# Graph stack over dense adjacency matrices: neighbouring strips loaded and multiplied in pairs, and four of a batch's sixteen turning steps given to VectorE

## The chip, the cores and the metric

The kernel runs on one core of a Trainium2 chip. The metric is the device time of one execution in microseconds (us), taken as the median of several runs. The engines are called as the profile calls them: PE (TensorE, matmuls and transposes), PEld (its weight loads), DVE (VectorE), ACT (ScalarE), POOL (GpSimd), SP (SyncE, which issues the loads); SBUF is the on-chip memory, PSUM the small memory that PE writes.

## The reference

There are 8 batches, each with x (2048 x 64) and an adjacency matrix A (2048 x 2048, 16 MB in float32). Everything is float32. LN is a layer norm over the 64 channels.

```python
h = relu(LN(x));  K = 0.5 * (A + A.T) * sigmoid(U @ U.T)      # U: 2048 x 16
d = rsqrt(max(K.sum(-1), 1e-12))
x = x + w_scale * (K * d[:, None] * d[None, :]) @ h            # the "K product"
h = relu(LN(x));  x = x + ((A + I) @ h) / (A + I).sum(-1)      # MEAN
h = relu(LN(x));  H = h                                        # CONV0, CONV1, CONV2
for Wm, Ws, b in layers:
    H = A @ (H @ Wm.T) + H @ Ws.T + b                          # relu after the first two
x = x + H
h = relu(LN(x));  x = x + (A @ h) / max(A.sum(-1), 1)          # MESSAGES
```

So a batch needs A once beside its own transpose, to make K, and five more products with A, for which PE wants the transpose of A as the moving operand.

## The kernel before, in words

Each batch goes through two phases, and the second phase of batch b runs beside the first phase of batch b+1.

The **products** (MEAN, CONV0, CONV1, CONV2, MESSAGES) read the whole transposed matrix from SBUF, tile `aT` (16 MB). A product is 16 groups (`("group", b, p, g, m)`, L764 to L790) of four matmuls each, a batch 80 groups. They are the backbone of PE's instruction order.

The **strips** make K and the transpose of the next batch. A strip is 128 rows of A, cut in two halves of 1024 columns; a half is a *unit*, so a batch has 16 strips and 32 units. In the kernel before, units 2i and 2i+1 are the two halves of strip i. Below, a *step* (or run) is a pair of units that are worked on together: 16 steps in a batch. For a unit these instructions are issued:

- SP loads the unit's rows into the ring `nat` (L361, 512 KB, 4 KB rows), and the mirrored block of columns into the ring `col` (L349, 512 KB in pieces of 128 columns, 512 bytes each).
- PE turns the column block with eight 128x128 transposes into PSUM (L702). ACT copies that to SBUF (L476; `wt`, which is part of `col`) and ACT's queue stores it to `turned_adj` in device memory (L480), from where it is later loaded into `aT` (L381, the "fills").
- ACT sums the rows (L461), DVE adds rows and turned block (L601), PE makes the logits U @ U.T (L715), ACT the sigmoid (L486), DVE multiplies and sums (L608).
- When both units of a strip are there, POOL works out rsqrt of the degree in ten small instructions and scales the strip of h (L411 to L427, `degree`), and PE adds the strip's K product into `kacc` (`kprod`, L728). Only then are the strip's `nat` slots free for SP's next loads (L357).

`nat` has 6 slots of one unit, `col` 4 (6 in the first batch), `wt` 2. Every engine runs one list, `steps`, in order; `schedule` writes it. Into the 80 groups it places the parts of the strips by the table `STRIP_AT` (a number is a group's position in the batch): the row sums of step i at STRIP_AT[i] - 1, its transposes and stores at STRIP_AT[i], its add, logits and multiply two positions on, and `kprod` of the strip before at three positions on. Step 2 is placed by the table `FOLLOW` instead. SP's order of loads is `transfers`. The layer norms of the next batch (`xnorm`, `xscale`) stand at positions 1 and 28.

Before the 80 groups of batch 0 lies the **head**: batch 0's 32 units one after the other, with no products beside them. There the rows are loaded into the parts of `aT` that are not yet filled. The tile `uT` holds U transposed in float16, copied from PSUM at its start (L444 on ACT, L571 on DVE, with a write step of 16 elements).

## Time and profile before

| | before |
|---|---|
| median of 3 runs | 1912.78 us (1905.65 to 1913.06) |
| profiled execution, its own time | 1906.57 us |
| its span (first to last instruction) | 1904.8 us |
| PE busy | 1826.8 us (96%) |
| DVE busy | 1082.1 us (57%) |
| ACT busy | 837.3 us (44%) |
| POOL busy | 475.5 us (25%) |
| DMA: mean rate | 270 GB/s |
| granted PE clock, mean | 0.989 of full |

Busy time is time in which an instruction of that engine was under way. The span leaves out some 1.8 us that lie around it. A row of the timeline gives the start in us from the span's start, the duration, the engine, the line, the operation, what it writes and reads, and how many instructions were merged; brackets hold idle time before it and what ended it. "DMA share" is the mean busy share of the core's 16 DMA engines by the time their packets took; where packets of several queues overlap it goes over 1.

### The profile page before, as it was taken

The numbers are of one execution on the slowest core, as the hardware profiler recorded it, in microseconds if no ns is written. First come the engines' busy times: TensorE is split into PE (matmuls) and PEld (weight loads), VectorE is DVE, ScalarE is ACT, GpSimd is POOL, SyncE is SP. The second block draws the span as 40 slices with busy tenths as digits, with TensorE's granted clock in tenths as the row PEclk, the third lists the DMA queues.
The fourth block names the chain that finished last, engine by engine and source line by source line (L and its number), as shares of the span: only waits on it lengthen the run. The fifth ranks groups of instructions, "written<-read, shape, count | busy, mean of one in ns | idle before, by whom it ended". The sixth has DMA issues, their size and how long they took to land.

```text
span 1904.8 us, 26992 instructions
## 1 busy us (share of the span) xinstructions
PE 1826.8 (96%) x10056; PEld 754.4 (40%) x10056; DVE 1082.1 (57%) x1979; ACT 837.3 (44%) x1142; POOL 475.5 (25%) x1416
## 2 busy tenths in 40 slices
PE   5768999999999999999999999999999999999898
PEld 3333444334443444434443334433444334433332
DVE  7777455765466554665547654477546765463303
ACT  8863465225642355524554245532555235540000
POOL 3651233112330133311332124310243113330000
PEclk8999999999999999999999999999999999999999
DMA  9973698978989699996899978998798978968000
GB/s 309 340 241 119 214 304 270 402 260 259 314 280 416 214 288 296 305 397 216 283 291 340 349 237 285 298 364 312 234 294 277 409 236 278 296 209 339 1 1 11
DMA packets 385460, 513.81 MB, mean 270 GB/s; under 512 B 47282, under 2 KB 309554, under 8 KB 370994
## 3 DMA queue, kind: packets, MB, share of 16 engines
q1 hardware_dynamic: 352930, 394.50, 64.1%
q10 hardware_dynamic: 32400, 117.59, 15.3%
q8 instruction: 80, 1.31, 0.3%
q14 instruction: 50, 0.41, 0.1%
HBM read 390.40 MB, written 121.63 MB: 269 GB/s over the span
## 4 chain that ended last, share of the span: by engine, by line
PE 86%; DVE 7%; issue 2%; ACT 2%; POOL 2%; DMA 0%; DVEq 0%; POOLq 0%
PE pacc L784 57%; PE unit L702 11%; PE kacc L728 10%; PE unit L715 3%; PE pacc L761 2%; PE pacc L754 2%; PE pacc L737 1%; DVE stat L646 1%; DVE xb L628 1%; DVE tmp L627 1%; DVE xb L629 1%; DVE tmp L625 1%; DVE nat L601 0%; ACT uT L444 0%; DVE tmp L544 0%
## 5 line engine op out<-in xcount | busy, mean ns | idle before, releaser
L784 PE MATMUL pacc<-aT,stat 128*64 128x512 f32 x5120 | 1167.0, 598 | 6.3 <-issue 5.0
L784 PEld LDWEIGHTS pacc<-aT,stat 128*64 128x64 f32 x5120 | 345.5, 137 | 664.2 <-issue 660.2
L601 DVE TENSOR_TENSOR nat<-nat,col 128x1024 f32<-128x1024 f32 x224 | 264.6, 1221 | 209.6 <-ACT col L476 208.6
L608 DVE SCALAR_TENSOR_TENSOR nat<-nat,unit 128x1024 f32<-128x1024 f32 x228 | 269.3, 1218 | 174.9 <-ACT unit L486 174.7
L486 ACT ACTIVATE unit<-unit 128x1024 f32<-128x1024 f32 x246 | 238.2, 1008 | 292.3 <-PE unit L715 292.3
L476 ACT ACTIVATE col<-unit 128x1024 f32<-128x1024 f32 x224 | 217.4, 1021 | 268.7 <-PE unit L702 268.2
L411 POOL TENSOR_TENSOR tiny<-kdeg 128x1 f32<-128x1 f32 x128 | 36.5, 285 | 1009.9 <-DVE nat L608 973.7
L702 PE MATMUL unit<-ident,col 128*128 128x128 f32 x1968 | 248.2, 279 | 16.1 <-DVE aT L608 6.8
L702 PEld LDWEIGHTS unit<-ident,col 128*128 128x128 f32 x1968 | 217.1, 142 | 102.9 <-DVE nat L608 50.2
L461 ACT ACTIVATE nat<-nat 128x1024 f32<-128x1024 f32 x230 | 240.8, 1055 | 0.2 <-DMA nat<-in_adj 0.2
L728 PE MATMUL kacc<-nat,xs 128*64 128x512 f32 x920 | 219.2, 597 | 5.2 <-POOL xs L427 5.2
L646 DVE COPY stat<-pacc 128x512 f32<-128x512 f32 x48 | 33.1, 690 | 190.1 <-PE pacc L754 190.1
L502 ACT ACTIVATE yT<-pacc 128x512 f32<-128x512 f32 x32 | 19.1, 597 | 223.2 <-PE pacc L784 223.2
L728 PEld LDWEIGHTS kacc<-nat,xs 128*64 128x64 f32 x920 | 64.5, 137 | 127.9 <-issue 120.5
L418 POOL TENSOR_SCALAR tiny<-tiny 128x1 f32<-128x1 f32 x128 | 79.8, 624 | 14.0
L715 PE MATMUL unit<-uT 64*128 64x512 f16 x492 | 77.0, 384 | 6.4 <-issue 6.4
L427 POOL TENSOR_SCALAR xs<-hk,dcol 128x64 f32<-128x64 f32 x128 | 66.7, 521 | 13.2
L761 PE MATMUL pacc<-hT,wT 128*64 128x512 f32 x192 | 51.0, 610 | 17.3 <-DVE stat L646 17.3
L425 POOL TENSOR_TENSOR dcol<-tiny 128x1 f32<-128x1 f32 x128 | 32.0, 250 | 113.3 <-issue 102.8
L754 PEld LDWEIGHTS pacc<-wT,hT 128*64 128x64 f32 x768 | 45.8, 139 | 27.8 <-issue 24.9
L506 ACT ACTIVATE hT<-pacc,bcol 128x512 f32<-128x512 f32 x32 | 22.0, 686 | 73.3 <-PE pacc L784 73.3
L419 POOL TENSOR_SCALAR tiny<-tiny 128x1 f32<-128x1 f32 x128 | 49.7, 388 | 11.2
(99 smaller groups left out, 1150.4 us busy)
## 6 DMA issues: line engine op xcount, KB each, us to landing
col<-in_adj SPq DMA_DIRECT2D x256, 512.0 KB, 8.7
nat<-in_adj SPq DMA_DIRECT2D x230, 512.0 KB, 5.6
turned_adj<-col ACTq DMA_DIRECT2D x224, 512.0 KB, 7.8
aT<-turned_adj SPq DMA_DIRECT2D x56, 2048.0 KB, 15.2
aT<-in_adj SPq DMA_DIRECT2D x26, 512.0 KB, 8.5
xb<-in_x SPq DMA_DIRECT2D x8, 512.0 KB, 10.1
out<-xb SPq DMA_DIRECT2D x16, 256.0 KB, 10.3
aT<-in_L_gnn_U ACTq DMA_DIRECT2D x1, 128.0 KB, 3.1
```

The lines of the kernel that those rows point to most:

```text
L418: then(nc.gpsimd.tensor_scalar(q, r, r, v, ALU.mult, ALU.mult))
L461: nc.scalar.activation(rows, rows, ACT.Copy, accum_out=rsum[:, u // 2, u % 2:u % 2 + 1])\
L476: nc.scalar.activation(to, unit_pair(k, u)[:, :], ACT.Copy).then_inc(turned_ready, 1)
L486: nc.scalar.activation(bank[:, :], bank[:, :], ACT.Sigmoid, scale=1.0 / U_SCALE ** 2)\
L601: nc.vector.tensor_tensor(rows, rows, turned_rows, ALU.add).then_inc(sum_ready, 1)
L608: nc.vector.scalar_tensor_tensor(rows, rows, 1.0, unit_pair(k, u)[:, :], ALU.mult, ALU.mult, accum_out=kdeg[:, u // 2, u % 2:u % 2 + 1]).t ...
L702: mm = nc.tensor.transpose(unit_pair(k, u)[:, j * P:(j + 1) * P], col[:, s, j * P:(j + 1) * P], ident[:, :])
L715: mm = nc.tensor.matmul(unit_pair(k, u)[:, e * CHUNK:(e + 1) * CHUNK], uT[e * C:(e + 1) * C, 0, i * P:(i + 1) * P], uT[e * C:(e + 1) * C, ...
L728: mm = nc.tensor.matmul(kacc[g][e * C:(e + 1) * C, :], xs[:, i % 2, :], tiles_of(rows, e), start=(i == 0), stop=(i == STRIPS - 1))
L754: mm = nc.tensor.matmul(pacc[g][e * C:(e + 1) * C, j * P:(j + 1) * P], hT[:, g, o:o + C], wT[:, 2 * (p - CONV0), :], start=True, stop=True)
L761: nc.tensor.matmul(pacc[g][e * C:(e + 1) * C, :], wT[:, 2 * (p - CONV0) + 1, e * C:(e + 1) * C], hT[:, g, :], start=True, stop=False, skip ...
L784: mm = nc.tensor.matmul(pacc[g][e * C:(e + 1) * C, :], rows[:, t, :], tiles_of(aT[:, t, g * PAIR:(g + 1) * PAIR], e), start=(first and t = ...
```

## The change

The units are numbered anew. A step r is now one half (1024 columns) of two neighbouring strips, 2j and 2j+1 with j = r // 2, and its two units are these two strips; the step after it is the other half of the same two strips. What follows from this or goes with it:

- **Column loads** take both strips' columns at once, 256 columns or 1 KB a piece (two DMAs of 512 KB a step, as before, L434 of the new kernel).
- **Four steps on VectorE** (`VECTOR_RUNS`, steps 4, 7, 10 and 13, not in batch 0): their columns come in eight DMAs of 128 KB, in pieces of 32 columns or 128 bytes, which place each 32x32 block where its transpose belongs (L429). One DVE instruction a unit (a transpose within 32x32 blocks, 128x1024, L701) then writes the turned unit into `wt`. PE's sixteen transposes and ACT's two copies of these steps are gone.
- **The K product in pairs.** A strip's degree is complete only when both steps of its pair are multiplied. POOL works out both strips' degrees together in 13 small instructions instead of 2 x 10, then scales each strip; PE's two `kprod` follow seven positions after the pair's second step (`KPROD_AFTER`).
- **Rings:** `nat` has 8 slots. The room comes from `yT` and `tmp`, which are gone (the folds and the norms' scratch use `hT`, with waits on ACT's folds), and from half of `uT`.
- **uT** is written with 8 contiguous elements in a run, its right side is kept as `uT_chunks`.
- **Positions:** the second layer norm of the next batch at 4 instead of 28, step 1 of batch 1 at 8 instead of 5, the second norm after the K product at 74 instead of 78.
- In the head, a pair's `kprod` come 8 and 9 units after its first unit, and rows use six tiles ahead in `aT` and four unit-sized places in other tiles.

```diff
-NAT, COL, TURNED = 6, 4, 2
+NAT, COL, TURNED = 8, 4, 2
-TILES_AHEAD = NAT // 2
-HEAD_LAG = 4
+TILES_AHEAD = 6
+IN_TILES = STRIPS - TILES_AHEAD
+KPROD_LAG = (8, 9)
+
+VECTOR_RUNS = (4, 7, 10, 13)
...
-SECOND_STRIP_AT = [-1, 5] + STRIP_AT[2:]
+SECOND_STRIP_AT = [-1, 8] + STRIP_AT[2:]
-XNORM_AT = (1, 28)
-LAST_KPROD_AT = 67
+KPROD_AFTER = 7
+XNORM_AT = (1, 4)
-K_FOLD_AT, K_ROWS_AT, K_NORM_AT = 68, 69, (69, 78)
+K_FOLD_AT, K_ROWS_AT, K_NORM_AT = 68, 69, (69, 74)
...
-        done = u - 1 - HEAD_LAG
-        if done >= 0 and done % 2 == 0:
-            head.append(("kprod", 0, done // 2))
+        head += [("kprod", 0, i) for i in range(STRIPS) if i // 2 * 4 + KPROD_LAG[i % 2] == u]
...
-                if i and i - 1 not in (follows - 2, follows - 1):
-                    behind[first + at + 3].append(("kprod", k, i - 1))
-            behind[first + LAST_KPROD_AT].append(("kprod", k, STRIPS - 1))
+                if i % 2 and i > 1:
+                    behind[first + at + KPROD_AFTER] += [("kprod", k, i - 1), ("kprod", k, i)]
...
+    def strip_of(u):
+        return u // 4 * 2 + u % 2
+
+    def half_of(u):
+        return u // 2 % 2
+
+    def on_vector(k, u):
+        return k > 0 and u // 2 in VECTOR_RUNS
...
-            return uT[:, j // 2, :].rearrange("c (p t) -> c t p", t=T)[:, (j % 2) * H:(j % 2 + 1) * H, :]
+            return uT[:, :].rearrange("c (p t) -> c p t", t=T)[:, :, j * H:(j + 1) * H]
...
+                    if on_vector(k, 2 * r):
+                        for a in range(4):
+                            for e in range(2):
+                                o = (2 * j + e) * P + a * 32
+                                to = col[a * 32:(a + 1) * 32, s + e, :].rearrange("r (g q) -> r g q", q=32)
+                                sp.dma_start(to, adj[k, h * PAIR:(h + 1) * PAIR, o:o + 32]
+                                             .rearrange("(g r) q -> r g q", r=32)).then_inc(col_loaded[s], 16)
+                    else:
+                        for q in range(2):
+                            o = h * PAIR + q * CHUNK
+                            sp.dma_start(col[:, s + q, :].rearrange("p (t m) -> p t m", m=2 * P),
+                                         adj[k, o:o + CHUNK, 2 * j * P:2 * (j + 1) * P]
+                                         .rearrange("(t p) m -> p t m", p=P)).then_inc(col_loaded[s], 16)
...
                     if k:
-                        sp.wait_ge(k_used, (n - NAT) // 2 + 1)
+                        last = n - NAT
+                        sp.wait_ge(k_used, last // UNITS * STRIPS + strip_of(last % UNITS) + 1)
...
-                pool.wait_ge(k_ready, 2 * strips + 2)
+                pool.wait_ge(k_ready, k * UNITS + 4 * j + 4)
...
+                elif name == "turned":
+                    _, k, u = step
+                    if not on_vector(k, u):
+                        continue
+                    s = col_slot(k, u // 2)
+                    dve.wait_ge(col_loaded[s], 16 * col_count(k, u // 2))
+                    turned_slot_free(dve, k, u)
+                    nc.vector.transpose(turned_to(k, u), col[:, s + u % 2, :]).then_inc(flipped, 1)
```

How the order moves, at three places. First PE, in batch 0, from the transposes of step 5 of batch 1 on: `L702` are transposes, `L784` product groups (x4 is one group), `L715` logits, `L728` K products, `L754` and `L761` parts of CONV0 and CONV1. Before:

```order
L702 MATMUL unit<-ident,col 128x128 x16
L784 MATMUL pacc<-aT,stat 64x512 x8
L715 MATMUL unit<-uT 128x512 x4
L784 MATMUL pacc<-aT,stat 64x512 x4
L761 MATMUL pacc<-hT,wT 64x512 x2
L728 MATMUL kacc<-nat,xs 64x512 x4
L702 MATMUL unit<-ident,col 128x128 x16
L784 MATMUL pacc<-aT,stat 64x512 x8
L754 MATMUL pacc<-wT,hT 64x128 x8
L715 MATMUL unit<-uT 128x512 x4
L784 MATMUL pacc<-aT,stat 64x512 x4
L761 MATMUL pacc<-hT,wT 64x512 x2
```

The same place after; the lines are 814 for transposes, 893 for groups, 825 for logits, 837 for K products, 863 and 870 for the others. It begins with the transposes of step 6:

```order
L814 MATMUL unit<-ident,col 128x128 x16
L893 MATMUL pacc<-aT,stat 64x512 x8
L863 MATMUL pacc<-wT,hT 64x128 x8
L825 MATMUL unit<-uT_chunks,uT 128x512 x4
L893 MATMUL pacc<-aT,stat 64x512 x4
L870 MATMUL pacc<-hT,wT 64x512 x2
L893 MATMUL pacc<-aT,stat 64x512 x4
L837 MATMUL kacc<-nat,xs 64x512 x8
L893 MATMUL pacc<-aT,stat 64x512 x4
L825 MATMUL unit<-uT_chunks,uT 128x512 x4
L893 MATMUL pacc<-aT,stat 64x512 x8
```

After step 6 no transposes follow for step 7 (its logits, the second `L825`, stand without them), and K products come as x8, two strips in a row, where before each step had its x4.

Second, DVE in the same stretch, steps 4 to 7 of batch 1; `L701` is the new transpose, `L707` the add (before `L601`), `L714` the multiply (before `L608`), `L753` a copy for the convolutions (before `L646`). After:

```order
L701 STREAM_TRANSPOSE col<-col 128x1024 x2
L707 TENSOR_TENSOR nat<-nat,col 128x1024 x2
L714 SCALAR_TENSOR_TENSOR nat,kdeg<-nat,unit 128x1024 x2
L753 COPY stat<-pacc 128x512
L707 TENSOR_TENSOR nat<-nat,col 128x1024 x2
L714 SCALAR_TENSOR_TENSOR nat,kdeg<-nat,unit 128x1024 x2
L753 COPY stat<-pacc 128x512
L707 TENSOR_TENSOR nat<-nat,col 128x1024 x2
L714 SCALAR_TENSOR_TENSOR nat,kdeg<-nat,unit 128x1024 x2
L701 STREAM_TRANSPOSE col<-col 128x1024 x2
```

Before, adds and multiplies alternate there with nothing but the copies between them; the two `L701` pairs (steps 4 and 7) are new and stand ahead of their step's adds, and what DVE does later waits behind them.

Third, PE at the opening of batch 0's products, where batch 1's steps 0 and 1 are turned. Before:

```order
L702 MATMUL unit<-ident,col 128x128 x16
L784 MATMUL pacc<-aT,stat 64x512 x8
L715 MATMUL unit<-uT 128x512 x4
L784 MATMUL pacc<-aT,stat 64x512 x16
L702 MATMUL unit<-ident,col 128x128 x16
L784 MATMUL pacc<-aT,stat 64x512 x8
```

After:

```order
L814 MATMUL unit<-ident,col 128x128 x16
L893 MATMUL pacc<-aT,stat 64x512 x8
L825 MATMUL unit<-uT_chunks,uT 128x512 x4
L893 MATMUL pacc<-aT,stat 64x512 x28
L814 MATMUL unit<-ident,col 128x128 x16
L893 MATMUL pacc<-aT,stat 64x512 x8
```

Seven groups (x28) instead of four (x16) stand now ahead of the transposes of step 1.

## Rows read from the trace of the kernel before

**Rows 1.** The page's first part: busy time by engine.

```profile
PE 1826.8 (96%) x10056; PEld 754.4 (40%) x10056; DVE 1082.1 (57%) x1979; ACT 837.3 (44%) x1142; POOL 475.5 (25%) x1416
```

**Rows 2.** Windows: stretch, its length, busy PE, PEld, DVE, ACT, POOL, clock, DMA share, GB/s.

```profile
0.00:50.00 50.00, 29.87 (x204) 19.35 (x204) 40.02 (x56) 40.53 (x48) 19.25 (x49) 0.83 1.05 311
50.00:100.00 50.00, 36.50 (x210) 18.75 (x212) 38.99 (x59) 44.03 (x61) 33.70 (x81) 0.97 1.11 340
100.00:150.00 50.00, 36.30 (x184) 15.09 (x180) 38.03 (x79) 28.71 (x41) 21.01 (x55) 0.93 0.65 197
150.00:200.00 50.00, 44.30 (x243) 18.62 (x241) 31.24 (x59) 14.26 (x20) 10.32 (x33) 0.97 0.39 127
```

**Rows 3.** Waits of PE from 250 us on: us in total, times, longest.

```profile
PE pacc L761 <- DVE stat L646: 15.1, 14, 1.4
```

**Rows 4.** Timeline of PE, steps 3 and 4 of batch 3, no gaps.

```profile
655.35 1.97 PE L702 MATMUL unit<-ident,col 128*128 128x128 f32 x16
657.25 3.65 PE L784 MATMUL pacc<-aT,stat 128*64 128x512 f32 x16
...
663.14 1.89 PE L728 MATMUL kacc<-nat,xs 128*64 128x512 f32 x8
664.96 1.97 PE L702 MATMUL unit<-ident,col 128*128 128x128 f32 x16
```

**Rows 5.** Groups by line: busy us, mean ns of one, idle before.

```profile
L601 DVE TENSOR_TENSOR nat<-nat,col 128x1024 f32<-128x1024 f32 x224 | 264.6, 1221 | 209.6 <-ACT col L476 208.6
L646 DVE COPY stat<-pacc 128x512 f32<-128x512 f32 x48 | 33.1, 690 | 190.1 <-PE pacc L754 190.1
```

**Rows 6.** Windows: steps 4 to 15 of batch 3, and the first 100 us.

```profile
664.90:795.40 130.50, 130.50 (x748) 55.49 (x748) 69.78 (x107) 73.38 (x100) 46.64 (x137) 1.00 0.89 285
...
0.00:100.00 100.00, 66.37 (x414) 38.10 (x416) 79.02 (x114) 84.56 (x108) 52.95 (x130) 0.90 1.08 325
```

**Rows 7.** DMA queues over the span: packets, MB, share of 16 engines.

```profile
q10 hardware_dynamic: 32400, 117.59, 15.3%
```

**Rows 8.** DMA in 40 slices of 1898 to 1904.8 us: two stores of 256-byte rows.

```profile
DMA  0000000019999997000000000001999999700000
GB/s 0 0 0 0 0 0 0 0 26 226 226 217 217 217 220 179 15 0 0 0 0 0 0 0 0 0 0 33 232 220 218 217 218 217 178 9 0 0 0 0
```

**Rows 9.** Waits of SP's queue in steps 4 to 15 of batch 3.

```profile
SPq L361 <- PE kacc L728: 84.9, 12, 9.1
SPq L349 <- PE unit L702: 23.1, 18, 10.9
```

**Rows 10.** Timelines of ACT and PE at the start: the copies of uT.

```profile
9.66 4.54 ACT L444 ACTIVATE uT<-kacc 128x1024 f16<-128x1024 f16 x1
13.70 4.78 ACT L444 ACTIVATE uT<-pacc 128x1024 f16<-128x1024 f16 x1
...
18.58 0.61 PE L715 MATMUL unit<-uT 64*128 64x512 f16 x2 [6.45 <-issue]
```

**Rows 11.** Timelines of ACT and PE late in the head.

```profile
111.31 1.02 ACT L476 ACTIVATE aT<-pacc 128x1024 f32<-128x1024 f32 x1
...
114.19 1.03 ACT L476 ACTIVATE aT<-unit 128x1024 f32<-128x1024 f32 x1
...
105.42 1.94 PE L728 MATMUL kacc<-aT,xs 128*64 128x512 f32 x8 [1.33 <-POOL xs L427]
...
117.37 1.94 PE L728 MATMUL kacc<-nat,xs 128*64 128x512 f32 x8 [1.33 <-POOL xs L427]
```

**Rows 12.** Timeline of PE: batch 0 waits for a unit's PSUM.

```profile
153.64 3.16 PE L702 MATMUL unit<-ident,col 128*128 128x128 f32 x16 [3.47 <-DVE nat L608]
```

**Rows 13.** Timelines of POOL and PE at step 15 of batch 3.

```profile
793.87 0.19 POOL L411 TENSOR_TENSOR tiny<-kdeg 128x1 f32<-128x1 f32 x1 [6.37 <-DVE nat L608]
...
797.14 0.76 POOL L427 TENSOR_SCALAR xs<-hk,dcol 128x64 f32<-128x64 f32 x1
...
800.53 1.89 PE L728 MATMUL kacc<-nat,xs 128*64 128x512 f32 x8
```

More of the change, by code:

```diff
@@ L129, in transfers @@
     order = []
-    for u in range(UNITS):
-        order += [("col", 0, u), ("nat", 0, u)]
-        if u == 0:
+    for r in range(RUNS):
+        order += [("col", 0, r), ("nat", 0, 2 * r), ("nat", 0, 2 * r + 1)]
+        if r == 0:
             order.append(("x", 0))
-        if 4 <= u < 10:
-            order.append(("weight", 0, u - 4))
+        if 2 <= r < 5:
+            order += [("weight", 0, 2 * r - 4), ("weight", 0, 2 * r - 3)]
     for k in range(1, batches + 1):
@@ L178, in graph_stack @@
     for s in steps:
-        if s[0] in ("turned", "sim"):
+        if s[0] == "sim" or s[0] == "turned" and not on_vector(*s[1:]):
             in_pair[s], held[pair_of(*s[1:])] = held[pair_of(*s[1:])], s
@@ L397, in _, with degree @@
             nc.gpsimd.memset(ones, 1.0).then_inc(const_zeroed, 1)
-            def degree(k, i):
-                strips = k * STRIPS + i
-                count = [strips * 9]
+            def degree(k, j):
+                pairs = k * STRIPS // 2 + j
+                count = [pairs * 13]
                 def then(ins):
@@ L429, in _ @@
+                assert count[0] == pairs * 13 + 13
+                for i in (2 * j, 2 * j + 1):
+                    if pairs:
+                        pool.wait_ge(k_used, k * STRIPS + i - 1)
+                    nc.gpsimd.tensor_scalar(xs[:, i % 2, :], hk[:, i, :], dcol[:, i:i + 1], None, ALU.mult)\
+                        .then_inc(dh_ready, 1)
             for k in range(B):
-                for i in range(STRIPS):
-                    degree(k, i)
+                for j in range(STRIPS // 2):
+                    degree(k, j)
```

285 lines of the change are left out of this document (165 added, 120 removed).

## The prediction, made before the changed kernel was run

> **What bounds the kernel now.** I read the busy times first. PE is busy for 1826.8 of the 1904.8 us, the next engine, DVE, for 57% [rows 1]. The question is where the other 78 us lie. The windows of the first 200 us answer it: PE is idle there for 20.1 + 13.5 + 13.7 + 5.7 = 53.0 us [rows 2]. That is the head and the opening of batch 0's products. From 250 us on PE hardly waits for anything: the largest wait is 15.1 us in 14 pieces, two a batch, for the copies of the convolutions [rows 3]. So from the first product on the kernel runs at PE's own pace, and PE work that is taken away there is worth its full length, as long as nothing else becomes the bound. What could become it is seen in the windows too. In steps 4 to 15 of a batch, where the changed steps lie, the DMA engines are busy for 89% of 130.5 us at 285 GB/s, while in the first 100 us they run at 108% by the same measure, 325 GB/s [rows 6]. I take 108% as their full rate. There is room, but not much.
>
> **The transposes that go.** A step's sixteen transposes take from 655.35 to 657.25 us, 1.90 us from start to start with no gap before or behind; step 4 is the same [rows 4]. Four steps in each of seven batches: 28 x 1.90 = 53.2 us off PE. All of it lies on the path.
>
> **What VectorE takes over.** 56 instructions on 128x1024 floats. The trace has no such operation. The nearest is the add over the same shape with two inputs, 1.221 us; a copy of 128x512 from PSUM is 0.690 us, so 1.38 us for twice the size [rows 5]. I take 1.22, between 1.02 (ACT's price is near that, as the timeline's copies of 1.02 show [rows 11]) and 4.8 us, the dearest pass over 1024 elements in the rows [rows 10]. In steps 4 to 15 DVE is busy for 69.8 of 130.5 us [rows 6]; with 8 x 1.22 = 9.8 us more it is at 79.6 of 122.9, and with 4.8 us each at 108: hidden in both cases. ACT loses 57 us, which it doesn't need there.
>
> **What the small pieces cost the DMA engines.** This decides the case. The store queue's 15.3% of 16 engines over 1904.8 us are 4663 us; it has 224 stores of 128 rows of 4 KB (the other packets are completions), so a 4 KB piece costs at most 163 ns of an engine. Pieces of 256 bytes run at 217 GB/s with the engines at nine tenths and more, 256 x 16 / 217 = 18.9 ns [rows 7, 8]. A straight line through both gives 14.1 ns for 128 bytes, 28.4 for 512 and 47.5 for 1 KB. Per engine, a step's columns (1 MB) were 128 pieces of 512 bytes, 3.64 us. An ordinary step now has 64 of 1 KB, 3.04 us; a VectorE step 512 of 128 bytes, 7.22 us. Over steps 4 to 15 that is 8 x 3.04 + 4 x 7.22 = 53.2 instead of 43.7 us, 9.5 us more. The stretch had 0.89 x 130.5 = 116.1 us of DMA work [rows 6]; now 125.6 us in 130.5 - 7.6 = 122.9 us, 102%. Full rate, 108%, would be 132.7. So at this price the loads just fit, with 7 us to spare, and I count nothing. The six further DMAs that SP issues in a VectorE step lie in its slack: SP waits there for 84.9 + 23.1 of the 130.5 us [rows 9]. The price of 128 bytes is the number I know least. From below it is 14.1 (I see no reason for less than the line); from above, the nearest rows bear 18.9 (as dear as 256 bytes) and 28.4 (as dear as 512). I take 14.1, since a fixed part and a part by size are what the two measured sizes show, and 256 bytes is the nearer of them.
>
> At 18.9 ns: 4 x 512 x 4.8 ns = 9.8 us more DMA work, 135.4 us, at full rate 125.4 us: the stretch is 2.5 us longer than PE's, 7 x 2.5 = 17.5 us.
>
> The Trainium skill bears on this at two places. "DMA: Bandwidth & Descriptors", how a descriptor splits into AXI transactions, says that a transaction must start at a 256-byte boundary, so a piece that starts elsewhere fetches bytes that it doesn't use; every second 128-byte piece of this change starts so. By that rule the price moves from the line toward that of 256 bytes; no row here shows an unaligned piece. The same page's specifications put the least transfer for line rate at 512 bytes and say that below it the DMA does a read-modify-write. The 256-byte rows don't bear this out: 18.9 ns lies well under the 28.4 of 512.
>
> **The head.** Its loads are at full rate for 100 us [rows 6], but ACT is as close: with POOL's waits around them, ACT's copies of two units stand 2.88 us apart (111.31 and 114.19), and 32 of these are 92 us [rows 11]. Three things change. (1) The copies of uT: ACT spends 4.54 + 4.78 us on two of them, and the first logits wait for DVE's [rows 10]. With runs of 8 elements I price 1024 elements like a plain copy, 1.38 us [rows 5], 6.6 us less on ACT; the first step now needs 1 MB of columns instead of 512 KB, 1.6 us at 325 GB/s. Net -5.0, between 0 (the stride in PSUM costs as much as the one in SBUF did) and -7. (2) PE waits for POOL at each strip's K product, 1.33 us at a time, over 12.0 us for four units (105.42 to 117.37) where ACT needs 4 x 2.88 = 11.5 [rows 11]; with a pair's products later the wait should go: 0.45 us for each of some six pairs, -2.6. The loads allow it, since 1 KB pieces take 0.6 us a step off them. (3) At the end, strip 14's K product waits with strip 15's for the common degree: one product of 1.7 us and the longer chain, +2.0. Together -5.6, from +3 to -9.
>
> **The opening of batch 0.** PE waits there 3.47 us for the PSUM of step 0 [rows 12]. The second step's transposes now stand three groups (3 x 1.8 = 5.4 us) later, which covers it: -3.5. Up to 2 us of it may come back, as DVE has the second layer norm in this place.
>
> **What could be late in the pairs.** POOL's chain for the last strip of batch 3 goes from 793.87 to 797.90 us for eleven instructions; with 13 and a scaling it is some 5.2. It would be ready at 799.1; PE would come to the product of strip 14, which now stands beside that of 15, at 800.53 - 1.8 = 798.7 [rows 13]. 0.4 us a batch, 7 x 0.4 = 3, with DVE on the port perhaps 2 us: 0 to 14. The pair of steps 2 and 3, with a VectorE step between, has about the same margin and is in this bound. The folds' new waits are for norms that stand ahead of them by four positions or more: nothing.
>
> **The sum** for the profiled execution, whose time is 1906.6 us: 1906.6 - 53.2 - 5.6 - 3.5 + 3 = 1847.3. The median of the runs, 1912.8, lies 6.2 above that execution, which is near the fastest; I add half of it: 1850 us.
>
> **Rivals.**
> (A) The forecast, PE stays the bound: 1850, its own range 1836 to 1863.
> (B) 128 bytes cost what 256 do, and the loads set the pace of the dense steps: 1850 + 17.5 = 1868. For it: the load rate is at 102% already at the lower price. Against it: the line.
> (C) Slower. The pieces cost what 512 bytes do, 28.4 ns. Then the stretch has 125.6 + 4 x 512 x 14.3 ns = 154.9 us of DMA work, 143.4 us at full rate, 20.5 more than PE's: 1850 + 144 = 1994. Its place is the row sums and transposes of the steps behind a VectorE step, whose loads stand in SP's queue behind 8192 small pieces. It decides from the price where the stretch costs the 8.5 us a batch that the rest brings (59.3 / 7): 131.4 x 1.08 = 141.9 us of work, 16.3 more than 125.6, 8.0 ns a piece, so from 22 ns. For it: nothing in the trace is shorter than 256 bytes but completions, and reads of 128 bytes out of 8 KB rows are scattered as none before. Against it: 256-byte pieces at 18.9. The read-modify-write of the Trainium skill's DMA page would be the reason for such a price.
> (D) The transposes go, but the pairs come too late: K products seven positions on, `nat` freed two strips at a time, and ACT's sums two positions behind it. If each pair costs PE 1 us (7 pairs, 7 batches) it is 49 us back: 1896. Against it: from the pair's products at position 28 to ACT's sums for step 6 at 30 lie step 5's transposes (1.90), two groups (3.65) [rows 4], its logits (0.6) and two sigmoids (2), 8.1 us, and the two loads that wait are 1 MB, 3.2 us at 325 GB/s.
>
> **How the numbers follow.** (A) 0.60, (B) 0.16, (C) 0.13, (D) 0.11. Within 0.5% (1903 to 1922; about what a measurement of this kernel can tell from no change) lie the upper end of (D) and what lies between (B) and (C): 0.06. Slower: 0.13. Faster: 0.81. The range leaves out (C) and a little below: 1834 to 1905.
>
> **What would show it.** PE's transposes fall by 448 and its busy time by some 53 us; idle PE in the first 200 us falls from 53 to about 45. In steps 4 to 15 of a batch PE shows no gaps, the stretch takes 123 us, and the DMA share is about 1.02. For (B) and (C) PE or ACT waits there for `nat` or `col` loads, and the stretch takes 125 or 143 us; VectorE steps' column loads land late. For (D) the K products wait for POOL. ACT's copies of uT at 4.5 us would show the head's term wrong. A DVE transpose above 5 us would make it wrong in a way I hold unlikely.

## The result, and the profile after

The changed kernel takes 1859.8 us (median of 4 runs, 1857.8 to 1864.4), the kernel before 1909.2 (4 runs, 1905.4 to 1913.1): a ratio of 0.9739, with an interval of 0.9717 to 0.9762. The forecast was 1850, range 1834 to 1905. The profiled execution took 1859.0 us with a span of 1856.9; the working gave 1847.3 for it. So 47.6 us came off where 59.3 were summed up. The difference is small against the gain, and most of it lies at one place.

From the page after: the busy times, the load queue (q1) and the store queue (q10), ACT's row sums, the new instruction, and the loads of the columns:

```profile
PE 1777.7 (96%) x9608; PEld 709.1 (38%) x9608; DVE 1138.2 (61%) x2036; ACT 782.4 (42%) x1087; POOL 310.5 (17%) x968
...
q1 hardware_dynamic: 425250, 394.51, 65.5%
q10 hardware_dynamic: 32400, 117.59, 17.0%
...
L555 ACT ACTIVATE nat<-nat 128x1024 f32<-128x1024 f32 x232 | 244.1, 1057 | 103.0 <-DMA nat<-in_adj 102.7
...
L701 DVE STREAM_TRANSPOSE col<-col 128x1024 f32<-128x1024 f32 x56 | 67.8, 1231 | 7.8 <-DMA turned_adj<-col 7.6
...
col<-in_adj SPq DMA_DIRECT2D x200, 512.0 KB, 8.2
col<-in_adj SPq DMA_DIRECT2D x224, 128.0 KB, 4.7
```

PE's busy time is 49.1 us less [rows 1], VectorE's transpose takes 1.231 us, and the stores show the same packets at 17.0% instead of 15.3% [rows 7]. ACT now stands idle for 103 us ahead of its row sums, for loads of `nat`; before it was 0.2. The windows of the first 200 us after:

```profile
0.00:50.00 50.00, 30.76 (x211) 21.06 (x212) 38.40 (x62) 38.15 (x54) 13.96 (x38) 0.86 1.02 337
50.00:100.00 50.00, 40.88 (x233) 20.78 (x233) 42.12 (x63) 48.86 (x68) 23.81 (x60) 0.94 1.05 363
100.00:150.00 50.00, 38.70 (x188) 15.62 (x185) 36.99 (x79) 19.99 (x29) 8.75 (x30) 0.93 0.43 148
150.00:200.00 50.00, 47.98 (x272) 19.49 (x272) 35.93 (x73) 20.10 (x28) 7.00 (x22) 1.00 0.60 187
```

Against [rows 2] PE is idle for 41.7 us instead of 53.0, 11.3 less; 8 were foreseen. PE's waits from 250 us on:

```profile
PE pacc L870 <- DVE stat L753: 15.1, 14, 1.4
PE unit L814 <- DVE nat L714: 10.3, 16, 2.1
```

The first line is the one of [rows 3]. The second is new: the transposes wait 16 times for their PSUM, which VectorE's multiply still reads. And the dense steps 4 to 15 of batch 3:

```profile
642.00:769.50 127.50, 124.48 (x682) 49.57 (x680) 75.03 (x103) 66.68 (x92) 28.91 (x99) 0.99 0.98 300
```

127.5 us, where 130.5 stood before [rows 6] and 122.9 were forecast, with PE idle for 3.0 of them. The DMA share is 0.98, not above its full rate.

To read each kernel in the same units I use one mark: the first transpose of MEAN in a batch, of the form `pacc<-ident,stat`. For batches 0 and 1 before (first fence) and after (second):

```profile
179.86 0.60 PE L745 MATMUL pacc<-ident,stat 128*128 128x128 f32 x4
...
407.56 0.60 PE L745 MATMUL pacc<-ident,stat 128*128 128x128 f32 x4
```

```profile
169.29 0.60 PE L854 MATMUL pacc<-ident,stat 128*128 128x128 f32 x4
...
390.36 0.60 PE L854 MATMUL pacc<-ident,stat 128*128 128x128 f32 x4
```

The start to the first mark holds the head and the opening; from mark to mark is one batch's period; the rest behind the last mark is 134.5 to 138.4 us in every kernel that I read. Before and after, the gain is thus split into 10.6 us saved at the start and 37.6 in the seven periods together. The marks are of the profiled execution alone, which is not always the median one: in e10, e11 and e12 it is the slowest of its runs, in e12 by 4.8 us. And the head of the change, which e1, e2, e3, e5, e7 and e8 leave as it is, ends anywhere from 168.4 to 171.7, so a difference of 3 us at the first mark says little.

| kernel | median us | ratio (95%) | first mark | the seven periods |
|---|---|---|---|---|
| before | 1909.2 | 1 | 179.9 | 6 x 227.7, 222.0 = 1588.1 |
| after | 1859.8 | 0.9739 (0.9717 to 0.9762) | 169.3 | 221.1 to 224.8, 216.4 = 1550.5 |
| e1 pairs alone | 1914.9 | 1.0030 (1.0018 to 1.0041) | 171.7 | 1608.0 |
| e2 steps in big pieces | 1854.8 | 0.9712 (0.9692 to 0.9732) | 169.4 | 1546.4 |
| e3 steps 5, 8, 11, 14 | 1877.5 | 0.9829 (0.9814 to 0.9845) | 168.4 | 1570.0 |
| e4 uT runs alone | 1905.8 | 0.9979 (0.9969 to 0.9989) | 179.9 | 1588.0 |
| e5 products between | 1851.5 | 0.9700 (0.9685 to 0.9714) | 168.5 | 1541.8 |
| e6 VectorE, old order | 1854.9 | 0.9722 (0.9706 to 0.9738) | 178.6 | 4 x 220.0, 2 x 220.6, 215.0 = 1536.1 |
| e7 steps 4, 7, 11, 14 | 1867.0 | 0.9785 (0.9770 to 0.9799) | 170.2 | 1556.6 |
| e8 six steps | 1864.7 | 0.9777 (0.9757 to 0.9797) | 171.7 | 1553.8 |
| e9 e6 with opening and uT | 1848.5 | 0.9681 (0.9663 to 0.9699) | 174.3 | 1535.1 |
| e10 e9, HEAD_LAG 5 | 1858.4 | 0.9733 (0.9715 to 0.9751) | 184.9 | 1537.0 |
| e11 uT strided again | 1867.3 | 0.9774 (0.9756 to 0.9792) | 177.1 | 1554.8 |
| e12 512-byte pieces | 1880.5 | 0.9850 (0.9829 to 0.9871) | 175.7 | 1569.2 |

Each ratio is against the kernel before on the same chip, whose medians there were 1907.4 to 1909.2. Where I compare two experiments below by their medians, they may be from two chips.

### The profile page after: what moved, and what is told of

Same layout as the page of the kernel before. It is cut to its first block, busy times and chain, and to the rows that moved or that the text cites. A ratio compares the mean times of both kernels' runs of the same rounds, so it can differ in the third digit from the quotient of the medians.

```text
span 1856.9 us, 25726 instructions
## 1 busy us (share of the span) xinstructions
PE 1777.7 (96%) x9608; PEld 709.1 (38%) x9608; DVE 1138.2 (61%) x2036; ACT 782.4 (42%) x1087; POOL 310.5 (17%) x968
## 3 DMA queue, kind: packets, MB, share of 16 engines
q1 hardware_dynamic: 425250, 394.51, 65.5%
## 4 chain that ended last, share of the span: by engine, by line
PE 74%; DVE 9%; DMA 6%; ACT 5%; issue 4%; SPq 1%; POOL 0%; ACTq 0%; DVEq 0%; POOLq 0%
PE pacc L893 49%; PE kacc L837 10%; PE unit L814 7%; DMA turned_adj<-col 4%; PE pacc L870 2%; PE unit L825 2%; DVE nat L714 2%; PE pacc L863 2%; ACT unit L578 2%; DMA nat<-in_adj 1%; PE pacc L846 1%; DVE nat L707 1%; ACT aT L567 1%; ACT col L567 1%; SPq L429 1%
## 5 line engine op out<-in xcount | busy, mean ns | idle before, releaser
L707 DVE TENSOR_TENSOR nat<-nat,col 128x1024 f32<-128x1024 f32 x224 | 264.3, 1217 | 175.6 <-ACT col L567 170.0
L714 DVE SCALAR_TENSOR_TENSOR nat<-nat,unit 128x1024 f32<-128x1024 f32 x230 | 271.8, 1218 | 122.7 <-ACT unit L578 122.4
L555 ACT ACTIVATE nat<-nat 128x1024 f32<-128x1024 f32 x232 | 244.1, 1057 | 103.0 <-DMA nat<-in_adj 102.7
L567 ACT ACTIVATE col<-unit 128x1024 f32<-128x1024 f32 x168 | 164.0, 1021 | 197.4 <-PE unit L814 189.8
L501 POOL TENSOR_TENSOR tiny<-kdeg 128x2 f32<-128x2 f32 x64 | 18.0, 281 | 1278.5 <-DVE nat L714 1225.4
L814 PE MATMUL unit<-ident,col 128*128 128x128 f32 x1520 | 198.8, 282 | 33.4 <-DVE nat L714 12.6
L814 PEld LDWEIGHTS unit<-ident,col 128*128 128x128 f32 x1520 | 169.4, 143 | 102.1 <-DVE nat L714 51.2
L753 DVE COPY stat<-pacc 128x512 f32<-128x512 f32 x48 | 33.1, 689 | 181.4 <-PE pacc L863 181.3
L603 ACT ACTIVATE hT<-pacc 128x512 f32<-128x512 f32 x32 | 19.1, 597 | 218.2 <-PE pacc L893 218.2
L825 PE MATMUL unit<-uT_chunks,uT 64*128 64x512 f16 x492 | 77.1, 384 | 2.7 <-ACT aT L567 2.3
L520 POOL TENSOR_SCALAR xs<-hk,dcol 128x64 f32<-128x64 f32 x128 | 76.4, 609 | 6.6
L701 DVE STREAM_TRANSPOSE col<-col 128x1024 f32<-128x1024 f32 x56 | 67.8, 1231 | 7.8 <-DMA turned_adj<-col 7.6
L863 PE MATMUL pacc<-wT,hT 128*64 128x128 f32 x768 | 50.8, 275 | 1.8 <-ACT hT L607 1.0
L825 PEld LDWEIGHTS unit<-uT_chunks,uT 64*128 64x128 f16 x492 | 14.9, 94 | 84.4 <-issue 74.4
## 6 DMA issues: line engine op xcount, KB each, us to landing
xb<-in_x SPq DMA_DIRECT2D x8, 512.0 KB, 13.5
```

The costliest lines, as they stand in the source:

```text
L520: nc.gpsimd.tensor_scalar(xs[:, i % 2, :], hk[:, i, :], dcol[:, i:i + 1], None, ALU.mult)\
L555: nc.scalar.activation(rows, rows, ACT.Copy, accum_out=rsum[:, i, h:h + 1])\
L567: nc.scalar.activation(turned_to(k, u), unit_pair(k, u)[:, :], ACT.Copy).then_inc(turned_ready, 1)
L707: nc.vector.tensor_tensor(rows, rows, turned_to(k, u), ALU.add).then_inc(sum_ready, 1)
L714: nc.vector.scalar_tensor_tensor(rows, rows, 1.0, unit_pair(k, u)[:, :], ALU.mult, ALU.mult, accum_out=kdeg[:, strip_of(u), half_of(u):hal ...
L814: mm = nc.tensor.transpose(unit_pair(k, u)[:, t * P:(t + 1) * P], blocks[:, u % 2, t, :], ident[:, :])
```

## The experiments

**e1: the pairs alone.** The changed kernel with no step on VectorE.

```diff
-VECTOR_RUNS = (4, 7, 10, 13)
+VECTOR_RUNS = ()
```

> The changed kernel with no step on VectorE (all sixteen are turned by PE, all columns come in 1 KB pieces). Undoing 28 x 1.90 us of transposes from 1858.6 us gives 1911.8 if nothing else moves. Theory 1 (small pieces: the row loads stand in SP's queue behind 8192 pieces of 128 bytes, which hold that queue for 8 to 13 us, ACT's row sums come late and PE waits for the PSUM of the step before): the 15 us of waits and stretched transposes vanish with the pieces, about 1896 us, a batch takes 227.7 us or less. Theory 2 (order: with the K products in pairs no product stands between the logits of steps 10 and 13 and the next transposes, so PE comes to a PSUM buffer too soon): the waits at steps 11 and 14 stay or grow, 1905 to 1912 us.

The periods are 230.6 us instead of 227.7: the pairs' order costs 2.9 us in each batch, 20 in all, and its head and opening bring 8.1 back; over the runs it is 0.3% slower than before, 3 us above the range of theory 2 and far from theory 1. The VectorE steps, added to that, take 57.5 us off (1608.0 to 1550.5). PE's timeline late in batch 3 shows where it loses:

```profile
776.57 0.60 PE L825 MATMUL unit<-uT_chunks,uT 64*128 64x512 f16 x4
777.10 1.94 PE L893 MATMUL pacc<-aT,stat 128*64 128x512 f32 x8
778.97 0.66 PE L846 MATMUL pacc<-ident,hT 128*128 128x128 f32 x4
779.67 2.23 PE L814 MATMUL unit<-ident,col 128*128 128x128 f32 x16
```

The logits go into the PSUM that the next transposes reuse, and these come 3.1 us behind them, two groups and one set of four between. They take 2.23 us instead of 1.97 [rows 4]: the first eight start when the first unit is free, the second eight wait for the other inside the block, and that wait has no brackets of its own (the single instructions show it: the ninth starts 0.32 us behind the eighth, most others 0.11 behind the one ahead).

How much of the loss lies there can be counted. I take the time from each start of a PE instruction to the next, give it to the later one, and sum over the seven periods. The transposes of `col` then hold 233.9 us before and 253.4 in e1: 19.5 of the 19.9 us. So the other parts that e1 holds too (eight `nat` slots, the folds through `hT`, the norms' positions, 1 KB pieces) cost PE nothing that shows.

**e2: the VectorE steps' columns in 1 KB pieces.** The transposes of VectorE stay, the 128-byte pieces go. What this kernel leaves out is the placement of the 32x32 blocks, so it is good for its time alone.

```diff
     def col_moves(k, r):
-        return 8 if on_vector(k, 2 * r) else 2
+        return 2
...
-                    if on_vector(k, 2 * r):
+                    if False:
```

> VectorE still turns steps 4, 7, 10 and 13, but their columns come as in the other steps, in two DMAs of 1 KB pieces; what it leaves out is the placement of the 32x32 blocks, so the turned blocks of these steps are not the right ones. Theory 1 (small pieces): PE's waits in the dense steps vanish, 15 us less than the changed kernel, about 1843 us. Theory 2 (order): the waits of 0.3 to 1.3 us at steps 11 and 14 stay, only the long ones (one batch of seven) go, 1852 to 1856 us.

5.0 us faster by the medians, though the two intervals overlap, and 4.1 by the periods, 3.3 of it in the one period of 224.8. PE's waits for VectorE's multiply fall from 10.3 to 6.3 us but do not go. ACT's idle time for `nat` falls from 103.0 to 21.7 us, and of these 81 us PE gets some 4 back. So the small pieces, their transport and their issue together, cost at most 4 to 5 us of the 12 that are missing, most of it at one place, and the rest is in the order.

What they do cost is seen on SP's queue in batch 3 after (the eight loads of a VectorE step stand in the row in the middle), and then on ACT:

```profile
676.47 2.58 SPq L434 DMA_DIRECT2D col<-in_adj  x2
...
683.81 13.48 SPq L429 DMA_DIRECT2D col<-in_adj  x8
697.34 2.35 SPq L450 DMA_DIRECT2D nat<-in_adj  x2
```

```profile
705.80 1.06 ACT L555 ACTIVATE nat<-nat 128x1024 f32<-128x1024 f32 x1 [4.57 <-DMA nat<-in_adj]
```

SP is held for 13.5 us in issuing eight loads, the longest of the 28 VectorE steps (the shortest is 7.8), and the `nat` loads stand behind it. They land late, and this becomes the one long wait of PE after: 2.12 us ahead of step 11 (shown below).

**e3: the neighbours on VectorE, steps 5, 8, 11 and 14.**

```diff
-VECTOR_RUNS = (4, 7, 10, 13)
+VECTOR_RUNS = (5, 8, 11, 14)
```

> The changed kernel with VectorE's steps at 5, 8, 11 and 14 instead of 4, 7, 10 and 13: the same number of transposes off PE and of small pieces, but the two steps at which PE waited for PSUM (11 and 14) are now turned by VectorE, which needs no PSUM. Theory 2 (order): these waits go, 1846 to 1852 us. Theory 1 (small pieces): they move one step on, 1855 to 1862 us.

A miss: 19.5 us slower than the change by the periods. PE's waits for the multiply double:

```profile
PE unit L814 <- DVE nat L714: 19.1, 19, 1.6
```

Steps 4, 7 and 10, now on PE, have their transposes one position behind the logits ahead of them and no product between, so the wait has only moved. By PE's starts the transposes of `col` hold 12.4 of the 19.5 us. Another 5.4 stand ahead of the folds' transposes (`pacc<-ident,hT`), where PE waits for ACT and ACT for VectorE's transposes (22.7 us), as in e7 below.

**e4: uT in runs, in the kernel before.**

```diff
         def u_from(j):
-            return u_bank(j)
+            return u_bank(j).rearrange("c t p -> c p t")
...
-            return uT[:, j // 2, :].rearrange("c (p t) -> c t p", t=T)[:, (j % 2) * H:(j % 2 + 1) * H, :]
+            return uT[:, j // 2, :].rearrange("c (p t) -> c p t", t=T)[:, :, (j % 2) * H:(j % 2 + 1) * H]
```

> The kernel before with one part of the change: the four copies of uT write eight contiguous elements at a time instead of one every 32 bytes. In the changed kernel a copy of 1024 elements took 1.0 to 1.2 us instead of 4.5 to 4.8. If the head is paced by ACT, which had two of them, 5 to 7 us go (1900 us for a profiled execution); if it is paced by the loads, which are at full rate for 100 us, 0 to 2 us go.

The first mark stays where it was (179.93 for 179.86) and the ratio is 0.9979: next to nothing. In the old head the time that ACT gets back at 10 us is waited away later. The largest wait of PE's in these 120 us stays the one for POOL:

```profile
PE kacc L728 <- POOL xs L427: 13.6, 10, 3.0
```

It was 14.6 us in the kernel before over the same 120 us.

**e5: two pairs' products moved between logits and transposes.** In the changed kernel the K product of strip 8 goes to position 47 and that of strip 12 to 60; those of 9 and 13 stay.

```diff
-                    behind[first + at + KPROD_AFTER] += [("kprod", k, i - 1), ("kprod", k, i)]
+                    for n in (i - 1, i):
+                        behind[first + {8: 47, 12: 60}.get(n, at + KPROD_AFTER)].append(("kprod", k, n))
```

> The changed kernel with two K products moved: strip 8's from position 48 to 47, in front of step 11's transposes, and strip 12's from 61 to 60, in front of step 15's; each then stands between the logits of one step and the transposes of the next. Theory 2 (order): the waits and the stretched transposes at steps 11 and 15 go, 1.0 to 1.2 us a batch, 5 to 8 us in all (1852 to 1855 us); step 14's stays. Theory 1 (loads): no change, within 2 us of 1860.

The periods sum to 8.7 us less than the change's, the time is 1851.5, and PE's wait for the multiply is nearly gone:

```profile
PE unit L815 <- DVE nat L715: 2.5, 7, 0.4
```

One K product of 1.9 us, which is the same work at another place, is enough to cover it. 3.6 of the 8.7 us are in the period of 224.8, where e2 had its 3.3: the long wait of step 11 goes either by the cover or by a load in time, so the gains of e2 and e5 must not be added.

**e6: the VectorE steps on the order of before.** Single K products, six `nat` slots and 512-byte pieces as before; only steps 4, 7, 10 and 13 go to VectorE, with four loads of 128-byte pieces for each half.

```diff
+VECTOR_RUNS = (4, 7, 10, 13)
...
+                    if on_vector(k, u):
+                        for a in range(4):
+                            o = i * P + a * 32
+                            to = col[a * 32:(a + 1) * 32, col_slot(k, u), :].rearrange("r (g q) -> r g q", q=32)
+                            sp.dma_start(to, adj[k, h * PAIR:(h + 1) * PAIR, o:o + 32]
+                                         .rearrange("(g r) q -> r g q", r=32)).then_inc(col_loaded[col_slot(k, u)], 16)
+                        continue
...
+                    nc.vector.transpose(wt[:, u % TURNED, :], col[:, s, :]).then_inc(flipped, 1)
```

> The kernel before (a step is a strip, single K products after each step, six nat slots, 512-byte pieces) with one part of the change: steps 4, 7, 10 and 13 of batches 1 to 7 turned by VectorE, their columns in four DMAs of 128-byte pieces for each unit. Theory 2 (the pairs' order is what costs the changed kernel 20 us and the steps on VectorE are worth their 53 us by themselves): a batch takes 220.1 us, 1853 to 1857 us, a little under the changed kernel although the head is not improved. Theory 1 (loads, the small pieces need the pairs' 1 KB pieces and eight slots): DMA work of 130 us in a stretch of 123, row loads behind the small pieces with a ring that is shorter; 1865 to 1885 us.

This is the cleanest of the runs. The periods fall from 227.7 to 220.0 and 220.6, 52.0 us in all, where 28 x 1.90 = 53.2 was worked out. The waits of PE hold almost nothing for the multiply:

```profile
PE pacc L804 <- DVE stat L685: 15.3, 14, 1.4
...
PE unit L745 <- DVE nat L647: 0.8, 3, 0.4
```

The pairs are not needed for the VectorE steps, and without them 52.0 of the 53.2 us of the transposes' gain are there, although ACT waits 66.9 us for `nat` here too. Loads as late as these cost PE next to nothing by themselves; they do where the cover is missing.

**e7: steps 4, 7, 11 and 14.**

```diff
-VECTOR_RUNS = (4, 7, 10, 13)
+VECTOR_RUNS = (4, 7, 11, 14)
```

> VectorE's steps at 4, 7, 11 and 14. By theory 2 a step's transposes wait for PSUM when they stand one position behind the logits of the step before with no K product between: in the changed order steps 4, 7, 10, 11, 14 and 15 do, and 13 is covered by the products of strips 10 and 11. So taking 11 and 14 instead of 10 and 13 removes the waits at 11 and 14 and adds a small one at 10: 1852 to 1857 us. If it is only that later loads move with it (theory 1): 1858 to 1862.

Another miss, 6.1 us slower than the change by the periods. It leaves one wait a batch, at step 15, and PE and ACT show why:

```profile
753.52 0.66 PE L846 MATMUL pacc<-ident,hT 128*128 128x128 f32 x4 [0.65 <-ACT hT L600]
755.77 2.47 PE L814 MATMUL unit<-ident,col 128*128 128x128 f32 x13 [1.59 <-DVE nat L714]
```

```profile
752.28 0.39 ACTq L572 DMA_DIRECT2D turned_adj<-col  x1
752.78 0.69 ACT L600 ACTIVATE hT<-pacc,bcol 128x512 f32<-128x512 f32 x1 [2.21 <-DVE col L701]
```

ACT issues the store of what VectorE turned, so it waits 2.21 us for VectorE with the activation of the hidden layer and step 14's sigmoids behind it. By PE's starts the transposes of `col` are 4.3 us cheaper than in the change, and those of the folds (`L846`), which wait for ACT's `hT`, 5.8 dearer; that is where this kernel loses. A transposition that moves to another engine moves its store's wait too.

**e8: six steps on VectorE.**

```diff
-VECTOR_RUNS = (4, 7, 10, 13)
+VECTOR_RUNS = (3, 5, 7, 9, 11, 13)
```

> VectorE's steps at 3, 5, 7, 9, 11 and 13, six instead of four: 14 more times 1.90 us off PE, and two more steps in 128-byte pieces. If PE stays the bound: 1860 - 27 = 1833 us. By the DMA budget (13.2 ns a piece as measured, 6.8 us a step instead of 3.0 for 1 KB pieces) steps 3 to 15 have some 8 us more work in 4 us less time, 111% of the engines, over the 108% of full rate, and every row load stands behind small pieces: 1840 to 1870 us, with ACT waiting for nat loads for over 150 us and PE behind it.

14 more sets of sixteen transposes, 26.6 us, go off PE, and the time is 4.8 us longer than the change's. ACT now waits 184.6 us for `nat` from 250 us on, after 98.3 in the change, and PE waits for ACT:

```profile
PE pacc L863 <- ACT hT L607: 21.2, 8, 3.2
```

By PE's starts this place (`pacc<-wT,hT`) is 22.9 us dearer than in the change. So in this order a fifth and sixth step bring nothing. That the load queue is what they run into is read from ACT's waits, and no run tested it.

**e9: the best of both.** e6 with the contiguous uT of e4 and the later second strip of batch 0.

```diff
-SECOND_STRIP_AT = [-1, 5] + STRIP_AT[2:]
+SECOND_STRIP_AT = [-1, 8] + STRIP_AT[2:]
```

> The kernel before with VectorE's four steps on the old order (1854.9 us measured), and two small parts of the change added: step 1 of batch 1 at position 8 instead of 5, and the copies of uT in runs of eight. The position takes away PE's wait of 3.5 us at the opening; the copies alone moved the first product by nothing in the trace (0.2% in the runs). 1849 to 1852 us. If the opening's wait only moves elsewhere: 1855.

1848.5 us, the fastest of all: 0.9681, 11.3 us under the change. The first mark comes 4.3 us before that of e6, of which 3.5 was foreseen for the opening. In steps 4 to 15 of batch 3 it does what the forecast said of the change:

```profile
646.00:769.00 123.00, 122.71 (x684) 48.71 (x682) 78.58 (x117) 66.01 (x90) 45.64 (x138) 1.00 1.01 308
```

123.0 us, PE idle for 0.3, and a DMA share of 1.01 (122.9 and 1.02 were worked out).

**e10: a longer lag in e9's head.**

```diff
-HEAD_LAG = 4
+HEAD_LAG = 5
```

> The same, and in the head each K product one unit later (HEAD_LAG 5 instead of 4). The changed kernel begins its first product 6 us earlier than before; if that comes from PE no longer waiting 1.1 to 1.3 us for POOL at each of the head's K products, half or more of it shows here: 3 to 6 us less than the run before it. If it comes from the 1 KB pieces or from the pairs' shorter work on POOL, nothing changes (within 1 us).

A miss: 3 to 6 us less were expected, and its first mark is 10.6 us later. The wait for POOL in the first 120 us (13.4 us in e9) is gone, and a dearer one has come for the units' PSUM:

```profile
PE unit L745 <- DVE aT L647: 14.4, 7, 3.2
PE pacc L745 <- DVE aT L647: 8.8, 4, 3.3
```

In e9 these two are 6.6 and 1.5 us. Why the multiply is late is seen one engine further back, in ACT's waits of the whole run:

```profile
ACT aT L505 <- PE kacc L771: 20.0, 13, 4.0
```

In the head ACT copies the turned block into a tile of `aT` that still holds the rows of an earlier strip, so it has to wait for that strip's K product. One unit later is too late: 19.2 of the 20.0 us lie in the first 120 us, and e9 has no such wait there.

**e11: uT strided again, in the changed kernel.** The edit undoes the contiguous copies (those of the chunks in the same way) and leaves all else.

```diff
         def u_from(j):
-            return u_bank(j).rearrange("c t p -> c p t")
+            return u_bank(j)
...
-            return uT[:, :].rearrange("c (p t) -> c p t", t=T)[:, :, j * H:(j + 1) * H]
+            return uT[:, :].rearrange("c (p t) -> c t p", t=T)[:, j * H:(j + 1) * H, :]
```

> The changed kernel with the copies of uT and uT_chunks written one element every 32 bytes again (4.5 us for 1024 elements instead of 1.0 to 1.2). By the prediction's head term (ACT paces the head, and had two of these copies) it is 5 to 7 us slower, 1865 us. If the head is paced by something else from its first units on, as the same part alone on the kernel before suggests, 0 to 3 us.

The runs are 7.5 us slower by their medians. In the profile the first mark is 7.8 us later and the first logits wait 6.5 us for the copy; the periods sum to 4.3 more, which this edit doesn't touch and which I take as what a profile of this order varies by (it is as much as e2 gained by its periods, so that gain rests on the waits that went with it). So the term that was nothing in e4 is real here.

**e12: 512-byte pieces in the pairs' order.** The ordinary steps' loads take one strip each, with 512-byte rows, instead of two strips with 1 KB.

```diff
-                            o = h * PAIR + q * CHUNK
-                            sp.dma_start(col[:, s + q, :].rearrange("p (t m) -> p t m", m=2 * P),
-                                         adj[k, o:o + CHUNK, 2 * j * P:2 * (j + 1) * P]
+                            o = (2 * j + q) * P
+                            sp.dma_start(col[:, s + q, :].rearrange("p (t m) -> p t m", m=P),
+                                         adj[k, h * PAIR:(h + 1) * PAIR, o:o + P]
```

> The changed kernel with the twelve ordinary steps' columns in 512-byte pieces again (each DMA takes one strip's columns). Per step 3.5 us of DMA work instead of 2.9, so in steps 4 to 15 some 5 us more, 105% where 108% is full rate. If the loads pace the dense steps or the head: 5 to 12 us slower. If PE's order does: 0 to 3 us.

A miss of both bounds: 20.7 us slower by the medians. In the profile, which is the slowest of the four runs, it is 6.4 at the first mark and 18.7 in the periods. The load queue's page line next to the one after shows the direct cost:

```profile
q1 hardware_dynamic: 527650, 394.51, 68.7%
```

68.7% of 1883.3 us is 1293.8, 77.5 us more than the 1216.3 after, for the same bytes. In the head PE now waits 19.3 us for column loads, after 8.2 in the change. In the periods 16.2 of the 18.7 us lie, by PE's starts, ahead of the logits and of the convolutions' products with the weights (`pacc<-wT,hT`), where PE waits for ACT; ACT waits 138.6 us for `nat` instead of 102.7. So late row loads are the way. Why they come so late here, while e6 has the same 512-byte pieces and periods of 220.0, is not settled. What differs is that `nat` slots come free two strips at a time in the pairs' order, so that the same queue time falls into shorter stretches. That is argued, not shown.

## Why the prediction was right in its time and wrong in one step

**The transposes, right.** 53.2 us were forecast, 52.0 measured in e6, where nothing else changes in the periods.

**VectorE's price, right; its waits were not looked for.** 1.231 us measured, 1.22 taken, and the waits of PE never name `L701`. But ACT issues the store of what VectorE turned, and stands still for it:

```profile
ACT unit L578 <- DVE col L701: 27.9, 11, 3.3
```

In the change ACT has the room; in e3 and e7 some of this reaches PE.

**The price of 128 bytes, right; rivals (B) and (C) fall.** After against e2 the load queue's share differs by 65.5% of 1856.9 less 61.2% of 1853.8 us, 81.7 us of 16 engines, 1308 us of one. That is the price of 229,376 pieces of 128 bytes less that of 28,672 of 1 KB. With 46 ns for 1 KB, the median duration of such packets in the trace after, a small piece costs 11.5 ns. The durations of the single packets give 13.0 ns (median) for 128 bytes, 18 for 256 and 27 for 512; the straight line gave 14.1, 18.9 and 28.4. (The 28.4 that the prediction set against the price of 256 bytes was itself a point of that line; now it is measured.) Every second small piece starts at an odd multiple of 128 bytes, and no dearer class is seen among them: at least nine in ten take 13 ns. So neither the alignment rule nor the read-modify-write that the Trainium skill's page "DMA: Bandwidth & Descriptors" states (how a descriptor splits into AXI transactions; the specifications) shows as a jump in these loads. Per byte a small piece is dearer, as the line has it: 128 bytes in 13 ns are 9.8 GB/s of an engine, 4 KB in 159 ns 25.8.

**"The six further DMAs that SP issues in a VectorE step lie in its slack", wrong in what follows, small in price.** Slack was counted, not how long SP is held: eight issues take up to 13.5 us, and ACT waits 103 us for `nat` where it waited for 0.2. All but 4 to 5 us of it (e2) stays off PE's path, as ACT has room, and with a cover ahead of the transposes (e6) all but 1.

**The head and the opening, right in sum, not in its parts.** The first mark comes 10.6 us earlier, 9.1 were forecast. The opening's wait of [rows 12] is gone:

```profile
149.09 1.97 PE L814 MATMUL unit<-ident,col 128*128 128x128 f32 x16
```

(e9 against e6: 4.3 for both parts it changes, 3.5 forecast for the opening). The uT term of 5.0 measures 7.8 in the changed head (e11) and 0 in the old one (e4). And the 1 KB pieces, which the prediction counted only as making room, are worth 6.4 at this mark (e12). 7.8 and 6.4 are together more than the 10.6 that there were to gain, so these parts don't add up: each arrives at the head's end only when nothing later in the head sets the pace. The prediction priced them one by one. Which of its neighbours the uT term needs is not shown. PE's wait for POOL in the first 120 us fell from 14.6 to 4.1 us, and that is one candidate; the loads are the other.

**The pairs, wrong: "0.4 us a batch, 7 x 0.4 = 3".** This is the step that failed: the prediction looked for the price at POOL's chain and put it at 3 us. They cost 20 us with all steps on PE (e1), and some 15.6 in the change (53.2 forecast less 37.6 measured), together with the late loads, of which e2 takes 4 away. The working looked for lateness at the K products themselves, at POOL's chain [rows 13], and from 250 us on no wait of PE's for POOL is among its seven largest, the least of which is 0.7 us. The loss sits at the transposes. Compare step 13 to 14 of batch 3 after, first, with the same place of e9:

```profile
741.92 0.61 PE L825 MATMUL unit<-uT_chunks,uT 64*128 64x512 f16 x4
742.46 1.94 PE L893 MATMUL pacc<-aT,stat 128*64 128x512 f32 x8
744.75 2.24 PE L814 MATMUL unit<-ident,col 128*128 128x128 f32 x16 [0.35 <-DVE nat L714]
```

```profile
740.78 0.61 PE L758 MATMUL unit<-uT 64*128 64x512 f16 x4
741.32 1.94 PE L827 MATMUL pacc<-aT,stat 128*64 128x512 f32 x8
743.09 1.89 PE L771 MATMUL kacc<-nat,xs 128*64 128x512 f32 x8
744.90 1.97 PE L745 MATMUL unit<-ident,col 128*128 128x128 f32 x16
```

From the logits to the transposes that overwrite their PSUM a sigmoid on ACT and a multiply on VectorE must pass:

```profile
742.36 1.93 ACT L578 ACTIVATE unit<-unit 128x1024 f32<-128x1024 f32 x2 [1.27 <-PE unit L825]
```

```profile
743.47 1.22 DVE L714 SCALAR_TENSOR_TENSOR nat<-nat,unit 128x1024 f32<-128x1024 f32 x1 [1.13 <-ACT unit L578]
...
744.61 1.22 DVE L714 SCALAR_TENSOR_TENSOR nat<-nat,unit 128x1024 f32<-128x1024 f32 x1
```

Logits start at 741.92, the first unit is free at 744.69, the second at 745.8. PE is back at 744.4, after 2.5 us of groups. In e9 a K product of 1.8 us stands between, and PE comes 4.1 us after the logits. Before, each step had its own product there. The pairs took every second one away, and so a block that looked like movable work was also the cover of a round trip of 2.8 us. The wait is 0.3 us for the first half and 0.3 for the second (2.24 against 1.97), at two to three steps a batch. Where a `nat` is late on top, the multiply comes later still and the whole of it is seen:

```profile
707.63 1.03 PE L870 MATMUL pacc<-hT,wT 128*64 128x512 f32 x4
710.78 3.12 PE L814 MATMUL unit<-ident,col 128*128 128x128 f32 x16 [2.12 <-DVE nat L714]
```

That is step 11 of batch 3, the period of 224.8, behind ACT's 4.57 us above. Three runs bear the mechanism out from different sides: e1 has it with no VectorE step, e5 takes 8.7 us of it away by moving two products, and e6 never has it. By PE's starts over the seven periods the transposes of `col` hold 190.1 us in the change, 178.8 in e5 and 173.6 in e6; the periods as a whole differ by 8.7 and another 5.7 us. So what e5 leaves lies at the transposes too, where step 14 has still no cover. Rival (D) had named the place in part ("the pairs come too late") and priced it at 1 us a pair, but expected PE to wait at the K products for POOL, and that did not come. Its sum of 49 us was too high by a factor of three, and the 3 us that I took instead came from POOL's chain, which was not late.

**The sum.** The pairs and the late loads cost 12.6 us more than the 3 that were put in, and the head and the opening brought 1.5 more than forecast. That is the 11.7 us between 1847.3 and 1859.0, but for 0.6. The time stayed inside the range because the range ran up to 1905, for rival (D)'s sake; the forecast's own range, 1836 to 1863, holds it by 3 us.

**What stays open.** Why the row loads of e12 are so late in the pairs' order; which neighbour the uT term needs; and whether six VectorE steps (e8) would pay in the old order.

## What to carry to other kernels

Before a block of instructions is moved on a busy engine, ask what it stood between: if the work behind it reuses a buffer that the work ahead of it hands to other engines, its length was the cover of that round trip, and both have to be timed together. Take a change of several parts apart on the old order too: here one part was worth 52 us by itself and another cost 20, and leaving the second out gave the faster kernel. A saving at the start counts only when nothing later in the same stretch sets the pace; the same edit brought 0 and 7.8 us in two heads. And two cures of one wait bring it back once, not twice (e2 and e5).

## What the runs showed of the hardware

- The cost of a piece on the load queue goes with size in a straight line down to 128 bytes: 13 ns, 18, 27, 46 and 159 ns for 128 bytes, 256, 512, 1 KB and 4 KB (median packet durations after, for 512 bytes before). I had held a jump possible.
- Issuing is not free: the eight loads of a VectorE step, 1 MB in 8192 pieces, held SP's queue for 7.8 to 13.5 us, and every load behind them waited with them. One such load took 0.3 to 5.2 us to issue, 0.7 in the median. The 13.5 us lie in a stretch where the engines run at a share of 0.98; that their backlog is what holds the queue is my reading, and no run tested it.
- The layout of a copy's output decides its time: 1024 elements of f16 written with a stride took 4.54 us on ACT [rows 10], in runs of eight 1.01 us; on VectorE it was 4.60 and is 1.23. The runs of eight are read from PSUM with a step of 256 bytes, so the step in what is read costs nothing of the kind:

```profile
10.09 1.23 DVE L671 COPY uT<-kacc 128x1024 f16<-128x1024 f16 x1 [3.07 <-PE kacc L793]
```
